# Graph attention with residual and layer norm: another order of TensorE's jobs and a longer warm-up of narrower matmuls

**Trace summary.** How to read it: one execution, slowest core, us unless ns; L and a number is a source line. 1 busy time by engine, 2 the same in 40 slices (tenths; PEclk the granted TensorE clock), 3 DMA queues, 4 the chain that set the end, 5 groups by cost and what they waited for, 6 DMA issues and landing times.

```text
span 122.2 us, 3348 instructions; the slowest of 8 cores (116.9 to 122.2 us)
## 1 busy us (share of the span) xinstructions
PE 108.9 (89%) x1428; PEld 87.2 (71%) x1428; DVE 79.8 (65%) x113; ACT 66.0 (54%) x107; POOL 50.8 (42%) x59
## 2 busy tenths in 40 slices
PE   7499999999992999999999399799999999997940
PEld 2077888888781878888888287588788888876840
DVE  0167867908999975960588809399957775731571
ACT  4234428768202134299820894340997548958851
POOL 1000000001990795999290150627954697033230
PEclk9999999999999679999999999999999999999999
DMA  3999999989920000042000230011234021522204
GB/s 91 198 241 306 332 254 355 333 206 357 303 41 0 5 0 0 13 100 66 0 0 5 67 93 19 5 39 47 51 81 137 0 89 47 154 64 88 89 0 172
DMA packets 9183, 13.60 MB, mean 111 GB/s; under 512 B 1360, under 2 KB 3920, under 8 KB 9168
## 3 DMA queue, kind: packets, MB, share of 16 engines
q1 hardware_dynamic: 8736, 12.99, 36.7%
q10 hardware_dynamic: 432, 0.39, 1.0%
HBM read 9.18 MB, written 2.10 MB: 92 GB/s over the span
## 4 chain that ended last, share of the span: by engine, by line
PE 79%; DVE 10%; DMA 4%; issue 4%; ACT 1%; SPq 0%; ACTq 0%
PE ps_r L795 13%; PE ps_r L797 12%; PE ps_r L796 11%; PE ps_r L903 6%; PE ps_r L907 6%; PE ps_r L904 6%; PE ps_r L886 5%; DVE wo_lo L586 4%; PE ps_s L867 4%; DMA x_raw<-in_xT 4%; PE ps_r L805 3%; PE ps_r L809 3%; PE ps_r L813 2%; DVE kT L607 2%; PE ps_s L809 2%
## 5 line engine op out<-in xcount | busy, mean ns | idle before, releaser
L355 POOL TENSOR_TENSOR resid<-resid,bo_rows 128x512 f32<-128x512 f32 x8 | 11.5, 1459 | 29.2 <-DMA resid<-in_x 29.2
L461 ACT COPY w_stage<-w_stage 32x512 f32<-32x512 f32 x32 | 19.7, 616 | 5.2 <-PE ps_r L886 4.6
L339 POOL TENSOR_TENSOR x_raw<-x_raw,row_max 128x1024 f32<-128x1024 f32 x8 | 15.2, 1907 | 17.0 <-DVE row_max L636 17.0
L346 POOL TENSOR_TENSOR x_raw<-x_raw,row_inv 128x1024 f32<-128x1024 f32 x8 | 15.2, 1907 | 5.7 <-DVE row_inv L642 5.7
L640 DVE TENSOR_REDUCE row_sum<-x_raw 128x16 f32<-128x1024 f32 x8 | 9.7, 1213 | 7.6 <-ACT x_raw L451 7.6
L903 PE MATMUL ps_r<-wo_hi,oT_hi 128*128 128x512 f32 (+1 forms) x36 | 13.0, 368 | 0.8 <-ACT oT_hi L468 0.8
L795 PE MATMUL ps_r<-wv_hi,x_hi 128*128 128x512 f32 x32 | 12.9, 404 | 0.0
L904 PE MATMUL ps_r<-wo_lo,oT_hi 128*128 128x512 f32 (+1 forms) x36 | 12.9, 366 | 0.0
L796 PE MATMUL ps_r<-wv_lo,x_hi 128*128 128x512 f32 x32 | 12.5, 391 | 0.0
L797 PE MATMUL ps_r<-wv_hi,x_lo 128*128 128x512 f32 x32 | 12.5, 390 | 0.0
L451 ACT ACTIVATE x_raw<-x_raw 128x1024 f32<-128x1024 f32 x8 | 8.4, 1053 | 4.5 <-POOL x_raw L339 4.5
(11 more groups left out here) (82 smaller groups left out, 225.4 us busy)
## 6 DMA issues: line engine op xcount, KB each, us to landing
resid<-in_x SPq DMA_DIRECT2D x4, 512.0 KB, 8.4
w_stage<-w_stage SPq DMA_DIRECT2D x32, 64.0 KB, 2.0
x_raw<-in_xT SPq DMA_DIRECT2D x7, 256.0 KB, 7.8
out<-resid SPq DMA_DIRECT2D x7, 256.0 KB, 2.0
w_stage<-in_Wk SPq DMA_DIRECT2D x4, 256.0 KB, 7.6
w_stage<-in_Wv SPq DMA_DIRECT2D x4, 256.0 KB, 8.7
x_raw<-in_Wo SPq DMA_DIRECT2D x4, 256.0 KB, 6.9
w_stage<-in_Wq SPq DMA_DIRECT2D x3, 256.0 KB, 8.1
```

Of the source, the lines that this page charges most:

```text
L339: nc.gpsimd.tensor_tensor(scores[p % SB], scores[p % SB], row_max[:, p % SB, :].unsqueeze(2).to_broadcast([P, HEADS, NODES]), ALU.subtract ...
L346: nc.gpsimd.tensor_tensor(scores[p % SB], scores[p % SB], row_inv[:, p % SB, :].unsqueeze(2).to_broadcast([P, HEADS, NODES]), ALU.mult).th ...
L355: nc.gpsimd.tensor_tensor(resid[:, p, :], resid[:, p, :], bo_rows[:], ALU.add).then_inc(resid_biased, 1)
L461: nc.scalar.copy(probsT[p % 2][quadrant(b, h), h], blocksT[p % 2][quadrant(b, h), h]).then_inc(diag_copied, 1)
```

**Timings so far.**

| | us |
|---|---|
| device time, median of 3 runs (lowest, highest) | 133.65 (132.08, 134.1) |
| the profiled execution: its own device time | 124.02 |
| its span on the slowest core, core 0 (the others 116.9 to 121.2) | 122.2 |
| TensorE matmul busy in the span | 108.9 (89%) |
| VectorE busy | 79.8 (65%) |
| ScalarE busy | 66.0 (54%) |
| GpSimd busy | 50.8 (42%) |
| share of TensorE in the chain that ended last | 79% |

**Task.**

```python
def gnn(x, mask, Wq, bq, Wk, bk, Wv, bv, Wo, bo):     # x: 128 x 64 x 512, mask: 128 x 64 x 64
    q, k, v = heads(x @ Wq + bq), heads(x @ Wk + bk), heads(x @ Wv + bv)
    scores = einsum("bhqd,bhkd->bhqk", q, k) / sqrt(32)
    attn = softmax(where(mask[:, None] == 0, -inf, scores))
    out = einsum("bhqk,bhkd->bhqd", attn, v)
    return merge_heads(out) @ Wo + bo

y = x + gnn(x, adj, ...)
out = (y - mean(y)) / sqrt(var(y) + 1e-5)             # over the 512 features
```

**Patch.** The jobs of TensorE get another order. In the first part `project_v(0)` moves behind `project_q(5)` and `project_k(6)`. Later v and output products stand in turn: `attend(2)`, `attend(3)` come ahead of `project_out(1)`, `attend(4)`, `attend(5)` ahead of `project_v(6)`, and `project_v(4)` to `(7)` each have one output product behind them. `score(4)`, `score(5)`, `attend(0)`, `attend(1)` stand in one row in both kernels. `BANK_TURNS` and the lists of VectorE, ScalarE and GpSimd are rewritten to match. The warm-up is 12 matmuls of 128 columns, where it was 4 of 256 columns. No operation of the computation is added or removed.

```diff
--- before.py
+++ after.py
@@ -32,7 +32,8 @@
     OB = 2
     BANKS = 4
     LAST = PAIRS - 1
-    WARM_UP = 4
+    WARM_UP = 12
+    WARM_UP_COLS = 128
     HALF = D // 2
 
     x_v = x.rearrange("b n d -> (b n) d")
@@ -217,10 +218,10 @@
 
 
         BANK_TURNS = [
-            [("q", 0), ("k", 4), ("q", 5), ("k", 7), ("v", 2), ("a", 1), ("o", 3), ("v", 7), ("o", 6), ("o", 8)],
-            [("q", 1), ("k", 5), ("q", 6), ("v", 1), ("o", 0), ("a", 1), ("o", 2), ("a", 2), ("o", 5), ("o", 7)],
-            [("q", 2), ("q", 4), ("k", 6), ("a", 0), ("v", 3), ("v", 5), ("a", 2), ("a", 3)],
-            [("q", 3), ("v", 0), ("q", 7), ("a", 0), ("o", 1), ("v", 4), ("v", 6), ("o", 4), ("a", 3)]]
+            [("q", 0), ("k", 4), ("k", 6), ("v", 1), ("o", 0), ("o", 1), ("o", 3), ("o", 4), ("a", 3), ("o", 8)],
+            [("q", 1), ("k", 5), ("v", 0), ("k", 7), ("v", 2), ("a", 1), ("v", 5), ("v", 6), ("a", 3)],
+            [("q", 2), ("q", 4), ("q", 6), ("a", 0), ("a", 1), ("o", 2), ("a", 2), ("v", 7), ("o", 6)],
+            [("q", 3), ("q", 5), ("q", 7), ("a", 0), ("v", 3), ("v", 4), ("a", 2), ("o", 5), ("o", 7)]]
 
         def banks_of(job):
             return [bank for bank, jobs in enumerate(BANK_TURNS) if job in jobs]
@@ -384,8 +385,8 @@
             add_output_bias(4)
             divide(0)
             divide(1)
+            shift(2)
             add_output_bias(5)
-            shift(2)
             shift(3)
             add_output_bias(6)
             add_output_bias(7)
@@ -396,15 +397,15 @@
             negate_mean(0)
             inverse_deviation(0)
             divide(4)
+            divide(5)
+            shift(6)
             negate_mean(1)
-            divide(5)
             inverse_deviation(1)
-            shift(6)
             shift(7)
             negate_mean(2)
             inverse_deviation(2)
+            divide(6)
             negate_mean(3)
-            divide(6)
             inverse_deviation(3)
             divide(7)
             negate_mean(4)
@@ -530,37 +531,37 @@
             q_to_sbuf(4)
             exponential(1)
             q_to_sbuf(5)
+            k_to_sbuf(6)
             copy_diagonal(0)
+            copy_diagonal(1)
             q_to_sbuf(6)
-            copy_diagonal(1)
-            k_to_sbuf(6)
             exponential(2)
+            exponential(3)
             q_to_sbuf(7)
-            exponential(3)
             k_to_sbuf(7)
             copy_diagonal(2)
             attention_hi(0)
+            copy_diagonal(3)
             attention_hi(1)
-            copy_diagonal(3)
             exponential(4)
+            exponential(5)
             sum_squares(0)
-            exponential(5)
             normalise(0)
-            sum_squares(1)
             attention_hi(2)
             attention_hi(3)
             copy_diagonal(4)
+            sum_squares(1)
+            copy_diagonal(5)
             normalise(1)
-            copy_diagonal(5)
             exponential(6)
             sum_squares(2)
             exponential(7)
             normalise(2)
+            attention_hi(4)
             sum_squares(3)
-            attention_hi(4)
-            normalise(3)
             attention_hi(5)
             copy_diagonal(6)
+            normalise(3)
             copy_diagonal(7)
             sum_squares(4)
             normalise(4)
@@ -734,11 +735,11 @@
             mask_scores(3)
             sum_rows(0)
             sum_rows(1)
-            v_to_sbuf(0)
+            find_max(2)
             transpose_blocks(0)
-            find_max(2)
             transpose_blocks(1)
             find_max(3)
+            v_to_sbuf(0)
             sum_rows(2)
             sum_rows(3)
             transpose_blocks(2)
@@ -747,36 +748,36 @@
             mask_scores(4)
             mask_scores(5)
             find_max(4)
+            find_max(5)
             v_to_sbuf(2)
             attention_lo(0)
             attention_lo(1)
-            find_max(5)
+            sum_rows(4)
             add_residual(0)
             mask_scores(6)
             mask_scores(7)
-            sum_rows(4)
             v_to_sbuf(3)
             sum_rows(5)
+            find_max(6)
+            transpose_blocks(4)
             add_residual(1)
-            transpose_blocks(4)
-            find_max(6)
             attention_lo(2)
             attention_lo(3)
             transpose_blocks(5)
             v_to_sbuf(4)
-            v_to_sbuf(5)
             find_max(7)
             add_residual(2)
+            v_to_sbuf(5)
             sum_rows(6)
             add_residual(3)
             sum_rows(7)
-            v_to_sbuf(6)
             transpose_blocks(6)
             attention_lo(4)
             attention_lo(5)
+            v_to_sbuf(6)
             transpose_blocks(7)
+            add_residual(4)
             v_to_sbuf(7)
-            add_residual(4)
             add_residual(5)
             attention_lo(6)
             attention_lo(7)
@@ -908,8 +909,8 @@
                     last.then_inc(projected, 1)
 
             for _ in range(WARM_UP):
-                nc.tensor.matmul(ps_r[:1, 0, :D // 2], nc.const_aps.tensor(0.0, [P, 1]),
-                                 nc.const_aps.tensor(0.0, [P, D // 2]), start=True, stop=True)
+                nc.tensor.matmul(ps_r[:1, 0, :WARM_UP_COLS], nc.const_aps.tensor(0.0, [P, 1]),
+                                 nc.const_aps.tensor(0.0, [P, WARM_UP_COLS]), start=True, stop=True)
             for c in range(CH - 1):
                 project_first("q", ps_r, c)
                 project_first("k", ps_s, c)
@@ -922,10 +923,10 @@
             score(2)
             score(3)
             project_q(4)
+            project_q(5)
+            project_k(6)
             project_v(0)
-            project_q(5)
             project_q(6)
-            project_k(6)
             project_q(7)
             project_k(7)
             project_v(1)
@@ -938,18 +939,18 @@
             score(6)
             score(7)
             project_v(3)
-            project_out(1)
             attend(2)
             attend(3)
+            project_out(1)
             project_v(4)
+            project_out(2)
             project_v(5)
-            project_out(2)
             project_out(3)
-            project_v(6)
             attend(4)
             attend(5)
+            project_v(6)
+            project_out(4)
             project_v(7)
-            project_out(4)
             project_out(5)
             attend(6)
             attend(7)
```

**Estimate beforehand.** TensorE was taken to bound the kernel, at 79% of the chain of waits that ended last. Reordering at zero and 1.7 us from the warm-up gave 133.65 - 1.7 = 131.9 us, range 129.8 to 134.2.

**Effect.** The kernel now needs 6.2% more time.

| | us |
|---|---|
| changed kernel, median of 9 runs (lowest, highest) | 132.4 (130.82, 134.25) |
| kernel before, all its runs of this comparison, median of 10 | 131.47 (123.58, 134.1) |
| ratio of the quick runs of both, with its 95% interval | 1.062 (1.047 to 1.077): slower |

The ratio compares runs at different clocks: to judge by their times, some executions of the kernel before (123.58 to 125.43 us) kept every core at full clock, as the profiled one did, and no run of the changed kernel was under 130.82 us.

What follows compares the result with a forecast made beforehand.

Steps and rivals of the forecast that it cites:

- The first real matmuls run warm, which saves 1.7 to 2.0 us: TensorE's start: 1536 dummy columns nearly close the idle time; of 2.0 us lost to a slow clock, 1.7 us is saved.
- The new order is worth nothing: TensorE's job order, between score(7) and attend(6): no wait to fill, only slack for the last pair's transposes; put at zero.
- More stops of TensorE behind attentions 2 and 3: After scores 6 and 7 or later: 2.1 us stops; two, with warm-up worth nothing, give 137.9 us; over 2% slower: 0.09.
- the sum, 133.65 - 1.7: Whole kernel: 133.65 us less 1.7 us for the warm-up, with the reordering at zero, gives 131.9 us.

**Why the prediction was wrong.**

**The main cause.** The longer warm-up works, and with it nearly every core loses TensorE's full clock. The real matmuls of all cores start warm (four wide ones, of 512 columns each, in 1.0 us) at 5 to 7 us, and between 9 and 12 us the granted clock goes from 1.00 to 0.81 and stays there: the core has fallen. Neighbouring cores, 0 and 1, 2 and 3 and so on, always fell together, so they are counted in pairs. With the longer warm-up alone, in the old order, all 24 pairs fell in 6 executions, where the kernel before had 13 of 44 fallen pairs in 11 on the same chip, and the kernel took 131.84 us against the 123 to 125 us that the kernel before takes there when no pair falls (ratio 1.063). Against the executions of before that had a fallen pair there it is not slower: they took 132.59 us or more. With the new order and the old warm-up 10 of 24 pairs fell, and an execution without a fallen pair took 125.37 us.

**"The first real matmuls run warm, which saves 1.7 to 2.0 us": right.** The first real matmuls came 1.0 us apart by fours on the slowest core, where a core of before took up to 2.07. On a chip where every execution of both kernels had fallen pairs the changed kernel took 132.27 us and the one before 133.99: 1.7 us less, ratio 0.990 (0.986 to 0.994). The inputs were ready early enough to carry the gain to the end. By core the gain is nearer to 1.2 to 1.5 us: fallen cores spanned 128.95 us against 130.15 on that chip, and with the longer warm-up alone 128.2 against 129.65 on another. How much of it is the length of the warm-up is less sure, as 8 matmuls of 128 columns, the old sum of columns, made cores quicker too (117.75 us against 119.8 at full clock, 127.75 against 129.65 fallen), and no run tells why.

**"The new order is worth nothing": right, to within 0.5 us.** With the old warm-up, on one chip, it left the median span of a full-clock core at 120.25 us (119.8 before) and of a fallen one at 129.25 (129.65 before). In the traces of the changed kernel TensorE's waits stayed at the same jobs: VectorE's masks ahead of score(2), the stop in attend(1), the copy after attend(7).

**"More stops of TensorE behind attentions 2 and 3", the way that I gave for a slower kernel: didn't come.** No trace of the changed kernel has such a stop; the one in attend(1) took 1.1 to 1.8 us instead of 1.5 to 2.2.

**The step that failed: the sum, 133.65 - 1.7, took every other time over unchanged.** It held the clock to be a given and had no term for what a warm start does to it. A fallen core needs 1.05 us for four wide matmuls instead of 0.91, 15% more, on TensorE's path of 109 busy us; that would be some 16 us, an estimate, if it all lay at that rate. TensorE's busy time rose by 12.0 us on the slowest core; small matmuls suffer less, those of two scores took 1.79 us instead of 1.70. The span lost is about 10 us: on one chip the median span of the kernel before was 119.8 us for cores at full clock and 129.65 for fallen ones. On fallen cores TensorE also has fewer stops (those in the scores, 0.9 to 2.6 us by core in the kernel before, are all but gone). Against 10 us the warm start's 1.7 is small.

**What the profile before had already shown.** The profiled execution took 124.02 us and the timed ones 132.08 to 134.1. I wrote that a difference is carried over in us, and didn't ask why two numbers for one kernel lie 8 us apart. They are two clocks: the profile showed cores at 0.977 to 0.999, and the timed ones were as long as executions with a fallen pair. The first timed executions have no record by core, but in the later ones of the same kernel every execution above 128 us had a fallen pair or more, and every one without took 127.4 us or less; the slowest core sets the time. With that seen, the question would have been what the change does to the share of fallen pairs. It also explains why my number of 131.9 lies close to the measured median of 132.4 and is still wrong in direction, which is luck and not a sign that the sum was sound: the three runs that I started from were all as long as fallen ones, so 131.9 is the time of a fallen execution less 1.7 us, and what the change took away are the executions in which nothing falls, 4 of 10 by their times in the first comparison and 3 of 11 by their clocks in the later one.

**What stays open.** A warm start was nearly always enough: 137 of 144 pairs fell in the kernels with the longer warm-up right ahead of the data. None of them was run on the chip where the kernel before had no fallen pair, so whether they fall there is not known. A warm start isn't needed for a fall. With the same dummies and then 2.2 to 3.6 us of idle time 12 of 28 pairs fell, without any warm-up 32 of 56, with the old warm-up 76 of 92, with the new kernel 48 of 48, all on one chip. In the traces the fall comes some 4 to 6 us after both cores of a pair have their full clock in dense work (near 11, 15 and 18 us in the three kinds of start), but other pairs pass that point unharmed, and no run here tells what decides.

The traces hold one more hint. Three of them have fallen pairs beside others, one each: that with a warm-up of 8 matmuls of 128 columns, that without a warm-up and that with idle time behind 12 of them. Each time the fallen pair was the one whose two cores were the first to be both at full rate (four wide matmuls in at most 1.0 us), at 6.3, 9.9 and 12.0 us, where the next pair followed at 8.5, 10.5 and 13.6 us. In the traces in which all pairs fell for good, all were there by 7.4 us, and in the two in which none fell the first was there at 8.7 us (the traces of the chip on which the clock came back are left aside). So it may count how early both cores of a pair run at full rate, but nine executions can't show it.

The Trainium skill, TensorE: Matmul & The Clock Gate, under "Seeing it yourself", tells of a peak-current limiter that takes the clock to 13/16, or 0.8125, once three cores of a die run dense matmuls. The level agrees with the 0.81 of the traces; that a current is the cause is shown by no run here. The same section of the Trainium skill has the whole die fall and stay down while the load lasts; here single pairs of a die fell beside pairs that kept 0.98, and on one chip the clock came back after 8 to 15 us, so for its reach and its length the measurement decides.

**What to carry to other kernels.**

Before summing up gains, compare the profiled execution's time with the timed ones and look at the granted clock and span of every core: two groups of times mean that a change can act through how often the slower group comes. On eight cores a warm-up that leads into dense matmuls while the clock is still up can cost more than it gives: here 1.7 us gained and some 10 us of span lost in the executions that had kept their clock. Where nearly every execution has a fallen pair anyway, the gain is all that is left of it. Compare such kernels at equal clock, core by core, and count the shares by themselves, several executions each on the same chip.

**What the runs showed of the hardware.**

Cores 0 and 1, 2 and 3, 4 and 5, 6 and 7 share the fall: in none of 140 executions did the two of a pair differ, while the two pairs of one die often did. The share depends on the chip as much as on the kernel: the kernel before had 13 of 44, 0 of 68 and 76 of 92 fallen pairs on three chips.

On the chip with none, the clock fell too, in both traces taken there and on all cores, but came back after 8 to 15 us. Core 0 of the kernel with the long warm-up and idle time there (stretch: us; busy us of PE, PEld, DVE, ACT, POOL; granted clock; DMA share; GB/s):

```profile
16.00:18.00 2.00, 2.00 (x10) 1.66 (x9) 1.30 (x3) 0.30 (x1) 0.00 (x0) 1.00 0.95 317
18.00:26.00 8.00, 8.00 (x33) 6.66 (x32) 5.50 (x10) 4.77 (x8) 0.00 (x0) 0.85 0.95 305
26.00:34.00 8.00, 8.00 (x32) 6.66 (x31) 2.43 (x5) 4.82 (x8) 1.89 (x2) 0.81 0.96 261
34.00:38.00 4.00, 4.00 (x130) 3.24 (x133) 4.00 (x3) 0.69 (x1) 3.57 (x3) 0.96 0.47 131
44.00:60.00 16.00, 16.00 (x72) 13.19 (x72) 10.27 (x12) 10.47 (x16) 15.06 (x10) 1.00 0.14 34
```

TensorE is busy from 16 to 38 us without a break. The clock is back at 1.00 from 35 us on, about a us before the small matmuls of the scores begin, and on core 4 of the same trace it came back at 29 us amid wide matmuls; so lighter work was not what brought it back. In both traces cores 4 to 7 fell once more, for some 4 us from 33 to 36 us on.
